# Attention: the transfer of a duo's turned maxima goes from ACT's queue to SyncE's, behind its refills

**Profiler page.** How to read it: one execution, slowest core, us unless ns; L and a number is a source line. 1 busy time by engine, 2 the same in 40 slices (tenths; PEclk the granted TensorE clock), 3 DMA queues, 4 the chain that set the end, 5 groups by cost and what they waited for, 6 DMA issues and landing times.

```text
span 934.2 us, 19818 instructions
## 1 busy us (share of the span) xinstructions
PE 749.0 (80%) x6004; PEld 508.0 (54%) x6004; DVE 622.9 (67%) x2777; ACT 411.4 (44%) x989; POOL 421.6 (45%) x603
## 2 busy tenths in 40 slices
PE   6888888779999163778887978889898868889980
PEld 3556666534556022556666656666676645446650
DVE  4479999665666334777886877778787736535546
ACT  3366665431222240454554544455554434334444
POOL 2254554325330564534465564634242435555550
PEclk9799999799999585799998998979899989999995
DMA  9999000004997241277745564545455112222218
GB/s 204 371 406 357 13 13 24 13 12 162 402 405 288 67 140 34 81 199 245 200 131 163 149 179 135 150 132 158 141 162 141 42 41 57 66 66 78 71 51 269
DMA packets 83752, 140.57 MB, mean 150 GB/s; under 512 B 11042, under 2 KB 42792, under 8 KB 83398
## 3 DMA queue, kind: packets, MB, share of 16 engines
q1 hardware_dynamic: 74086, 121.96, 40.6%
q0 software_dynamic: 8416, 16.86, 6.3%
q10 hardware_dynamic: 1152, 0.52, 0.2%
HBM read 72.36 MB, written 44.83 MB: 125 GB/s over the span
## 4 chain that ended last, share of the span: by engine, by line
PE 48%; DVE 22%; issue 13%; DMA 5%; ACT 5%; SPq 3%; another core or an unknown queue 2%; POOL 1%; POOLq 0%; DVEq 0%; ACTq 0%
PE banks L1885 6%; PE banks L2025 3%; PE banks L1777 3%; PE bank L1795 3%; PE bank L1645 3%; PE bank L1910 3%; PE bank L1927 3%; DVE sb_scratch L1338 2%; PE bank L2039 2%; PE bank L1911 2%; DMA sb_S<-sb_mT 2%; DVE sb_st L1001 2%; PE bank L1946 1%; DVE sb_scratch L1336 1%
## 5 line engine op out<-in xcount | busy, mean ns | idle before, releaser
L899 ACT ACTIVATE sb_PT<-bank 128x384 f32<-128x384 f32 x256 | 121.4, 491 | 141.6 <-PE bank L1913 67.5
L1885 PE MATMUL banks<-sb_S 120*128 120x256 f32 x512 | 125.3, 329 | 29.6 <-DVE sb_mx L1338 16.0
L636 POOL DMA_INDIRECT sb_R<-slots_out,sb_gslot x96 | 98.7, 1028 | 87.4 <-ACT sb_PT L899 42.3
L1336 DVE CUSTOM_DVE_ANT_0 sb_scratch<-banks,sb_maskq 128x128 bf16<-128x128 f32 x256 | 74.0, 289 | 84.7 <-PE banks L1885 55.7
L1910 PE MATMUL bank<-sb_S 122*128 122x256 f32 x256 | 102.7, 401 | 13.2 <-DMA sb_S<-sb_mT 6.6
L1885 PEld LDWEIGHTS banks<-sb_S 120*128 120x128 f32 x512 | 85.6, 208 | 49.7 <-issue 33.4
L1338 DVE CUSTOM_DVE_ANT_0 sb_scratch<-banks,sb_maskq 128x256 bf16<-128x256 f32 x256 | 107.5, 420 | 0.0
L673 POOL TENSOR_SCALAR_AFFINE_SELECT sb_PT<-sb_PT 128x256 f32<-128x256 f32 x128 | 52.7, 414 | 110.6 <-ACT sb_PT L899 107.8
L704 POOL DMA_INDIRECT rows_out<-sb_yd,sb_dest x71 | 69.1, 973 | 58.2 <-DVE sb_dest L1541 38.2
L2025 PE MATMUL banks<-sb_w1d,sb_xdT 128*128 x142 | 76.5, 621 | 1.7 <-issue 1.4
L1911 PE MATMUL bank<-sb_S 122*128 122x256 f32 x256 | 75.6, 295 | 0.0
(11 more groups left out here) (325 smaller groups left out, 1764.8 us busy)
## 6 DMA issues: line engine op xcount, KB each, us to landing
sb_S<-sb_RR SPq DMA_DIRECT2D x56, 384.0 KB
rows_in<-sb_zrow SPq DMA_DIRECT2D x8, 2080.0 KB, 24.9
sb_w1r<-w SPq DMA_DIRECT2D x32, 512.0 KB
sb_w2r<-w SPq DMA_DIRECT2D x32, 512.0 KB
sb_S<-parts SPq DMA_DIRECT2D x128, 96.0 KB
parts<-sb_qkh SPq DMA_DIRECT2D x32, 256.0 KB
sb_xd<-rows_in SPq DMA_DIRECT2D x71, 65.0 KB
parts<-sb_qkl SPq DMA_DIRECT2D x16, 256.0 KB
```

Of the source, the lines that this page charges most:

```text
L636: pool.indirect_dma_start(out=R[:, grp.par, t * K0 + k, :], out_offset=None, in_=slots_out[:, :], in_offset=bass.IndirectOffsetOnAxis(ap=g ...
L899: act.activation(PT[:, i % 2, n, :], bank[4 + n % 2][:, P:512], ACT.Exp, scale=SCORE_SCALE).then_inc(s_exp, 1)
L1336: dve.tensor_tensor_reduce(spare[:, 0:P], own[:, P:2 * P], maskq[:, 0], 1.0, MASKED, ALU.add, ALU.max, accum_out=m[:, n // GB, n % GB, 0:1])
L1885: last = pe.matmul(bank[b][:, c * 2 * P:(c + 1) * 2 * P], SQ[0:KM, 2 * r + h, n0:n0 + P], keys, start=(c == 0), stop=(c == 1), skip_group_ ...
```

**Old kernel.**

| what | value |
|---|---|
| time, median of 3 runs | 868.55 us (868.26 to 872.26) |
| the profiled execution's own span | 934.2 us |
| PE busy over the span | 749.0 us (80%) |
| DVE busy | 622.9 us (67%) |
| ACT busy | 411.4 us (44%) |
| attention, 380 to 748 us: PE busy of 368.0 us | 315.4 us |
| attention: DVE, ACT, POOL busy | 283.9, 187.1, 176.0 us |
| attention: mean share of the DMA engines | 0.52 |

**Computes.**

```python
c_kv = x @ W_kv_down
k_rope = _rotary_apply(c_kv @ W_k_rope, cos, sin)
k = (c_kv @ W_k_up).reshape(Bb, Tt, NH, HD)
v = (c_kv @ W_v_up).reshape(Bb, Tt, NH, HD)
q = (x @ W_q).reshape(Bb, Tt, NH, HD)
q_rope = _rotary_apply(x @ W_q_rope, cos, sin)
scores = einsum('bqhd,bkhd->bhqk', q, k) + einsum('bqr,bkr->bqk', q_rope, k_rope)[:, None]
scores = where(causal, -inf, scores / sqrt(HD + D_R))
w = softmax(scores)
attn = einsum('bhqk,bkhd->bqhd', w, v).reshape(Bb, Tt, D_MODEL)
return attn @ W_o
```

**Patch.** ACT still copies the turned maxima to `mT`, but no longer waits for the copy and issues nothing. SyncE waits for the copy and issues the same transfer, in the slot of duo i for duo i+2, behind the two refills of that slot and ahead of the writes of `parts` in slots 1 and 3.

```diff
+            def shift_out(grp, i):
+                g, r = grp.g, i % RD
+                sp.wait_ge(s_mT, g * ND + i + 1)
+                sp.dma_start(SQ[KM:KS, 2 * r:2 * r + 2, :].bitcast(F32), mT[:, i % 2, :]).then_inc(s_shift[r], 16)
...
             for i in range(ND):
-                slots_of += [on(i, 3, fill, 1), on(i, 4, fill, 0)]
+                slots_of += [on(i, 3, fill, 1), on(i, 4, fill, 0), on(i, 2, shift_out)]
                 if i in (1, 3):
                     slots_of.append(((lambda side: lambda grp: write_parts(grp, side))(i // 2), NOW - 1))
...
             def shift_rows(grp, i):
-                g, r = grp.g, i % RD
+                g = grp.g
                 act.wait_ge(s_mTp, g * ND + i + 1)
...
                 act.activation(mT[:, i % 2, :], bank[7][0:16, 0:P], ACT.Copy).then_inc(s_mT, 1)
-                act.wait_ge(s_mT, g * ND + i + 1)
-                act.dma_start(SQ[KM:KS, 2 * r:2 * r + 2, :].bitcast(F32), mT[:, i % 2, :]).then_inc(s_shift[r], 16)
```

**Forecast.** PE, busy 315 of 368 us in the attention stretch, was taken as the bound, so only its waits counted: 4 us saved against 3 to 4 lost, near nothing, leaning faster to 867 us, range 858 to 878 us.

**After the run.** Run time went up by 1.7%.

The changed kernel takes 886.15 us (median of four runs, 884.79 to 887.67) against 870.4 us for the kernel before in the same comparison. The ratio is 1.0174, with a 95% interval of 1.0124 to 1.0223: it is slower, by 11 to 19 us, where 867 us was forecast with a range up to 878 us.

The account below looks back on a forecast made before the run.

Parts of the forecast that it names:

- the price of the late writes: Last writes of `parts` start 3 us later, perhaps the next group's first refill too; with second-head refills, 0 to 1 us charged.
- has most of a slot in hand: Second head's refill, now behind the copy of the maxima, has slack; PE waits for refills only 0.8 us before the change.
- The credit of 4 us for freeing ACT: PE's waits in attention: 3 us saved on exponentials, 1 us on values and their turn, from 40 us of issues removed.
- The danger that was named: Transfer stuck behind whole refills: one us more per duo, a third on PE, gives 890 us; half, 879, likelier; slower 0.27.
- PE's wait for the transfer: In attention, SyncE's transfer lands some tenths of a us later; the 6.6 us wait grows by half, 3 us lost.

**Why the prediction was wrong.**

The main cause: the changed kernel (886.15 us against 870.4 us, ratio 1.0174) puts a wait into SyncE's ordered list, and what stands behind that wait goes out late, first of all the second writes of `parts`. `parts` is the buffer in HBM from which SyncE refills the heads' rows; the second writes go out in slot 3, and the next group's first refill waits for them. The changed kernel with only those second writes put ahead of the transfer gave 1.0041 (1.0000 to 1.0082), and with both writes ahead 1.0081 (1.0048 to 1.0114), so that 0.9 to 1.3 points of the 1.7 hang on them. Set against runs of the kernel before at the same granted clock of TensorE (an estimate from 35 of them), the changed kernel loses 12.0 us and these two 2.1 and 1.9 us: some 10 us of 12 hang on the late second writes. The kernel before with SyncE's wait alone, ACT still issuing the transfer, loses 6.3 us by the same estimate, so the wait makes about half of the loss without any transfer moved; the rest goes with the transfer's own place in that list, by which the traces show the same writes and refills later still; no run sets that half apart.

- The step that failed is the price of the late writes. The prediction saw that the last writes of `parts` would stand behind a copy and start 3 us later, and said of the first refill of the next group: "It has about that much in hand; I charge 0 to 1 us in all." The writes did come later, by 4.1 us against a kernel that keeps their order. But the refill, issued 2.0 us later at the change of group read in detail, had about 1 us in hand, and the loss there is about 8 to 12 us over seven changes of group (0.0093 to 0.0133 of 870 us; some 10 us at equal clock), not 1 us. The slack was never counted from rows, though the trace of before had them: refill issued at 495.15 us, its first use at 500.73 us, 5.6 us apart. What the refill needs in between, about 4.65 us, shows in the changed kernel, where PE waits for it (4.4 to 4.7 us at six of the seven changes; at the other PE does not wait). The rows that were read instead stop at the refill's issue and show nothing of its use.
- The prediction left out that the refill of the next group's second head stands behind one more transfer. Together they make that refill 3.6 us later, and PE waits again at its use (1.49 us at the same change of group).
- That the refill of a second head "has most of a slot in hand" was near the mark for the refills inside a group. With SyncE held in the six slots without writes the ratio was 1.0074 (1.0026 to 1.0121), while PE waited for `parts` only 3.7 us. At equal clock that is 3.3 us, and it is not traced to a wait. With both writes put ahead of the transfer 1.0081 was left; most of that goes with the lower clock of those runs, and 1.9 us remain. These 2 to 3 us stay open.
- The credit of 4 us for freeing ACT does not show. The exponentials' waits behind the copy did go, 13.3 us in 19 cases, but PE's wait for exponentials is 4.5 us in 11 cases before and after; it was 3.3 to 5.4 us in the three kernels where ACT issues and SyncE only waits, and 3.8 to 4.2 us in the other three where SyncE issues. With the transfer on SyncE and the order of refills and writes kept, the ratio is 1.0006 (0.9972 to 1.0041): freeing ACT of 64 issues of 0.62 us, taken together with PE's longer wait for the transfer in that kernel (9.2 us in place of 6.6 us), is worth nothing that can be measured. No run has the one without the other.
- The danger that was named, the transfer stuck behind whole refills, is not what happened. PE's wait for the transfer, for which 3 us more were charged, fell from 6.6 to 4.7 us. Where it was put behind a whole refill it rose to 9.2 us, in a kernel as quick as the one before (ratio 1.0006). The Trainium skill, "DMA: Bandwidth & Descriptors", section "Issuing engines are not separate DMA queues", says that issuing from several engines only saves the sequencer the time of the issue. The trace agrees as far as it goes: the issue costs 0.62 us on ACT and 0.66 us on SyncE, and the transfer served PE about as well from either.

So the ACT side and the queue were given small prices, and no larger effect of either shows. The cost lay in the order of SyncE's list, which was charged 0 to 1 us.

**What to carry to other kernels.**

An engine that issues transfers in order and looks idle is not free to take one more: ask what its list holds behind the new wait, and follow each of those items to its use, not to its issue. Slack is the time from issue to first use less the time that the transfer needs; here 5.6 less 4.65 us, against 2 us of delay. Where an issue must move to another engine, put it at a point of that list where what is due soonest already stands ahead of it: with the transfer one place later SyncE still stood 36.6 us at the copies (165.9 us in the changed kernel), and the ratio was 1.0006.

**What the runs showed of the hardware.**

A wait for a semaphore, added to SyncE's list with no transfer moved, cost about half as much as the whole change: at equal granted clock 6.3 us of 12.0 us (a mean of 880.5 us against 870.3 us, part of which goes with lower clocks). The time of one and the same kernel went with TensorE's mean granted clock: 0.59 us longer for each 0.001 less, over 35 runs from 0.918 to 0.937. Sharing the queue cost little even in the extreme: in the second group a transfer issued right behind the 2 MB load of `w1d` made PE wait 4.1 us in the changed kernel, against 2.2 us at most in the kernel before; but with ACT's own queue and SyncE only waiting, PE's wait at that place was 4.0 us as well (4.2 us with SyncE waiting in six slots only), so that the queue explains little of it.
